# Three tiles' statistics and two normalisations placed among the evictions of a weight product

**Profiler page.** How to read it: one execution, slowest core, us unless ns; L and a number is a source line. 1 busy time by engine, 2 the same in 40 slices (tenths; PEclk the granted TensorE clock), 3 DMA queues, 4 the chain that set the end, 5 groups by cost and what they waited for, 6 DMA issues and landing times.

```text
span 1812.3 us, 29316 instructions; the slowest of 8 cores (1797.0 to 1812.3 us)
## 1 busy us (share of the span) xinstructions
PE 1616.0 (89%) x8816; PEld 774.1 (43%) x8816; DVE 1026.0 (57%) x1817; ACT 822.1 (45%) x1437; POOL 687.0 (38%) x780
## 2 busy tenths in 40 slices
PE   5899899999989989999969999799977999889994
PEld 2454455545444444444434444344433444434442
DVE  1675534444766665667755448464474554844666
ACT  4472314435444433434565446255443454544553
POOL 0000000004785876776604333534334343443334
PEclk9899999999999999999989999899988999999997
DMA  8592201205675775767863001500023000410004
GB/s 233 162 258 70 82 1 42 76 18 152 212 212 153 215 230 157 223 210 216 226 204 116 1 1 48 185 1 1 1 105 128 1 1 24 143 67 1 1 24 163
DMA packets 71670, 197.75 MB, mean 109 GB/s; under 512 B 15072, under 2 KB 15456, under 8 KB 71520
## 3 DMA queue, kind: packets, MB, share of 16 engines
q1 hardware_dynamic: 35808, 98.17, 17.1%
q0 software_dynamic: 31104, 80.94, 15.1%
q10 hardware_dynamic: 4608, 16.78, 3.3%
HBM read 142.46 MB, written 54.53 MB: 109 GB/s over the span
## 4 chain that ended last, share of the span: by engine, by line
PE 55%; DVE 17%; DMA 11%; issue 9%; POOL 4%; ACT 3%; DVEq 1%; ACTq 0%; SPq 0%; POOLq 0%
PE AV L695 8%; PE PQf L752 7%; PE PQf L775 5%; PE AV L618 5%; PE PQf L659 4%; PE AV L659 4%; PE AV L752 4%; DVE yA L1007 3%; PE AV L775 3%; PE PQf L650 2%; DMA sct<-scT 2%; DVE xr L998 2%; PE AV L650 2%; DMA wfs<-wst 2%; DVE xr L1007 2%
## 5 line engine op out<-in xcount | busy, mean ns | idle before, releaser
L695 PE MATMUL AV<-RK,ptr 128*128 128x512 bf16 x1056 | 264.2, 393 | 30.0 <-ACT xr L1210 29.1
L445 POOL DMA_DIRECT2D qwt<-qwT x96 | 58.4, 609 | 422.8 <-PE AV L695 422.8
L517 POOL TENSOR_TENSOR gTA<-yA 128x512 bf16<-128x512 f32 x96 | 99.6, 1040 | 233.2 <-ACT yA L1161 233.1
L517 POOL TENSOR_TENSOR gTB<-xr 128x512 bf16<-128x512 f32 x96 | 114.8, 1203 | 111.8 <-DVE xr L998 111.8
L695 PEld LDWEIGHTS AV<-RK,ptr 128*128 128x128 bf16 x1056 | 99.4, 100 | 131.6 <-issue 45.6
L1188 ACT COPY ptr<-PT 128x512 bf16<-128x512 bf16 (+3 forms) x144 | 77.9, 541 | 164.9 <-PE PT L684 164.7
L488 POOL TENSOR_TENSOR tw<-tw,sct 128x512 f32<-128x512 f32 x96 | 128.6, 1339 | 49.7 <-DMA sct<-scT 39.2
L752 PE MATMUL PQf<-hTbA,RK 128*128 128x512 bf16 x512 | 128.8, 400 | 3.5 <-ACT hTfB L1256 3.5
L659 PE MATMUL PQf<-RK,qT 128*128 128x512 bf16 (+2 forms) x528 | 124.6, 379 | 5.7 <-DVE qT L894 5.7
L998 DVE TENSOR_SCALAR xr<-PQf,b1c 128x512 f32<-128x512 f32 x64 | 47.3, 743 | 133.4 <-PE PQf L752 133.4
L752 PE MATMUL PQf<-hTbB,RK 128*128 128x512 bf16 x512 | 120.9, 379 | 0.0
(11 more groups left out here) (199 smaller groups left out, 3182.5 us busy)
## 6 DMA issues: line engine op xcount, KB each, us to landing
qwt<-qwT POOLq DMA_DIRECT2D x96, 256.0 KB, 4.9
sct<-scT POOLq DMA_DIRECT2D x96, 256.0 KB, 5.7
xr<-x ACTq DMA_DIRECT2D x32, 512.0 KB, 5.2
xr<-x SPq DMA_DIRECT2D x32, 512.0 KB, 5.8
x2s<-xr SPq DMA_DIRECT2D x32, 512.0 KB, 4.0
wfs<-wst POOLq DMA_DIRECT2D x48, 256.0 KB, 5.6
RK<-wfs SPq DMA_DIRECT2D x6, 2048.0 KB, 17.4
h0s<-x2nT SPq DMA_DIRECT2D x32, 256.0 KB, 5.4
```

Of the source, the lines that this page charges most:

```text
L517: g.tensor_tensor(out=sl(gT[e], m, 512), in0=ya, in1=ya, op=ALU.mult).then_inc(g_sq, 1)
L695: mm = t.matmul(AV1[:, h * 512:(h + 1) * 512], lhsT=ptr[:, (k % 2) * 512 + b * 128:(k % 2) * 512 + (b + 1) * 128], rhs=val(c, b, h), start ...
```

**Timings so far.**

| what | value |
|---|---|
| median of 3 runs | 1813.99 us (1810.3 to 1814.41) |
| the profiled execution | 1813.86 us |
| its span on the slowest core, core 7 | 1812.3 us |
| the spans of the eight cores | 1797.0 to 1812.3 us |
| busy share of the span: PE, DVE, ACT, POOL | 89%, 57%, 45%, 38% |
| chain that ended last: PE, DVE, DMA, issue | 55%, 17%, 11%, 9% |

**Task.**

```python
x = L0_attn_x                                  # (8, 4096, 1024), float32
x = x + layernorm(attn(layernorm(x)))          # one head of width 1024, causal
x = x + layernorm(ffn(layernorm(x)))
# attn: q, k, v = x@Wq, x@Wk, x@Wv; softmax(mask(q k^T) / 32) v @ Wo
# ffn, three times: y = gelu(LN(lin(h))); h = h + lin'(y)
# lin: weights dequantised from integers with scales per 16 columns, plus bias, plus a rank-32 term
```

**Patch.** The right half of the first weight product uses banks 0 to 5 only; its last two row blocks take banks 0 and 1 a second time. The two banks left over are the ones into which input tiles are transposed. TensorE transposes input tile 0 after row block 5 and input tile 1 after row block 7. VectorE takes the statistics of tiles 0, 1 and 2 after evictions 9, 11 and 13 (of 0 to 15), and normalises tiles 0 and 1 after the second and third of these. The loop of VectorE begins at `tt` = 3, and TensorE's transposes in its loop begin with tile 2. ScalarE's program is unchanged.

```diff
+PRE = 3
 # TensorE
+                def turn_x(k):
+                    bank = pt(pt_xa[k])
+                    t.wait_ge(v_xn, k + 1)
+                    for j in range(NJ):
+                        mm = t.transpose(sl(bank, j, 128), xn[:, (k % 2) * 1024 + j * 128:(k % 2) * 1024 + (j + 1) * 128],
+                                         ident[:])
+                    mm.then_inc(p_pt, 1)
                 t.wait_ge(a_wc, 24)
                 for m in range(NJ):
-                    t.wait_ge(v_wv, m + 1)
+                    t.wait_ge(v_wv, m + 1 if m < 6 else m + 3)
                     for j in range(NJ):
-                        mm = t.matmul(EIGHT[m], lhsT=wt(WVT, j, m), rhs=WOB[:, j * 1024 + 512:j * 1024 + 1024],
+                        mm = t.matmul(EIGHT[m % 6], lhsT=wt(WVT, j, m), rhs=WOB[:, j * 1024 + 512:j * 1024 + 1024],
                                       start=(j == 0), stop=(j == NJ - 1))
                     mm.then_inc(p_wv, 1)
+                    if m == 5:
+                        t.wait_ge(v_wv, 8)
+                        turn_x(0)
+                turn_x(1)
                 t.wait_ge(v_wv, 16)
                 for tt in range(NT + LA):
...
-                    if 1 <= tt <= NT:
-                        k = tt - 1
-                        bank = pt(pt_xa[k])
-                        t.wait_ge(v_xn, k + 1)
-                        for j in range(NJ):
-                            mm = t.transpose(...)
-                        mm.then_inc(p_pt, 1)
+                    if PRE <= tt <= NT:
+                        turn_x(tt - 1)
 # VectorE
+                def xstats(tt):
+                    k = tt % 4
+                    v.wait_ge(d_x[k], 16 * (tt // 4 + 1))
+                    x0 = k * 1024
+                    stats(tt, xr[:, x0:x0 + 512], xr[:, x0 + 512:x0 + 1024], mva).then_inc(v_sa, 1)
                 for o in range(16):
                     h, m = divmod(o, 8)
                     v.wait_ge(p_wv, o + 1)
                     v.tensor_copy(out=wvo[:, m * 1024 + h * 512:m * 1024 + (h + 1) * 512],
-                                  in_=EIGHT[m]).then_inc(v_wv, 1)
-                for tt in range(NT + LA):
+                                  in_=EIGHT[m % 6 if h else m]).then_inc(v_wv, 1)
+                    if o == 9:
+                        xstats(0)
+                    if o == 11:
+                        xstats(1)
+                        xnorm(0)
+                    if o == 13:
+                        xstats(2)
+                        xnorm(1)
+                for tt in range(PRE, NT + LA):
                     if tt < NT:
-                        k = tt % 4
-                        v.wait_ge(d_x[k], 16 * (tt // 4 + 1))
-                        x0 = k * 1024
-                        stats(tt, xr[:, x0:x0 + 512], xr[:, x0 + 512:x0 + 1024], mva).then_inc(v_sa, 1)
-                    if 1 <= tt <= NT:
+                        xstats(tt)
+                    if tt <= NT:
                         xnorm(tt - 1)
```

More of the change, by code:

```diff
@@ L622, in _ @@
                             mm.then_inc(p_vp, 1)
-                    if 1 <= tt <= NT:
-                        k = tt - 1
-                        bank = pt(pt_xa[k])
-                        t.wait_ge(v_xn, k + 1)
-                        for j in range(NJ):
-                            mm = t.transpose(sl(bank, j, 128), xn[:, (k % 2) * 1024 + j * 128:(k % 2) * 1024 + (j + 1) * 128],
-                                             ident[:])
-                        mm.then_inc(p_pt, 1)
+                    if PRE <= tt <= NT:
+                        turn_x(tt - 1)
                 def turn(n):
```

**Effect.** Run time stayed within half a per cent, down by 0.42%.

The changed kernel takes 1804.56 us (median of 7 runs) against 1813.99 us (median of 7 runs); the ratio is 0.9958, with a 95% interval of 0.9942 to 0.9973, which is 7.6 us less, from 4.9 to 10.5. Its profiled execution took 1804.22 us, with a span of 1802.7 us on the slowest core, core 6. The mean span of a core is then 1802.7 +- 0.9 us before (95% interval; 47 dies, from all the runs of this study) and 1795.1 +- 1.3 us after (14 dies): 7.6 us less.

The account below looks back on a forecast made before the run. Where the change acts, TensorE waits for VectorE, so what is cut before the first value projection leaves the path: 9.7 - 3.1 - 0.4, about 6.2 us saved from 1813.99 us; likeliest 1808.0 us, range 1803.5 to 1812.0.

Parts of the forecast that it names:

- VectorE's work in a row sets the first projection: Behind the first weight product TensorE waits for VectorE's statistics (1.51 us per tile) and normalisations (0.79 us); first projection at 62.38.
- 9.7 us become 3.1, and the last eviction comes 0.4 us later, so 6.2 us net: Last eviction to first value projection: one statistic, normalisation and transpose set remain, 3.1 for 9.7 us; eviction 0.4 us later.
- Six banks cost nothing: Right half of the first weight product: reusing banks costs no time, as they were evicted long before.
- The clock, left open between 1.2 us gained and 2 us lost: First value projection, 4.78 us, or 3.62 at full clock: its clock after the shorter idle time was left open.
- the two cases: TensorE's clock holds over the 2.7 us idle time, another 1.2 us gained; or falls and recovers late, 1 to 2 us lost.
- Loads of inputs and weights may return part of it: From 80 us, TensorE full and DMA engines at 0.97: input loads may return part of the gain, though also issued earlier.
- The strongest way to the other side: Earlier start runs into input and query/key weight loads; casts and second weight product wait, later stages misalign: 1817 us; slower 0.02.

**Why the prediction was right.**

The forecast was 1808.0 us, from 1803.5 to 1812.0, and faster by more than 0.3% as the likelier side (0.53, against 0.45 for within 0.3%); measured were 1804.56 us, a ratio of 0.9958 (0.9942 to 0.9973). The interval reaches just into the 0.3%, so that choice is borne out by its middle and not beyond doubt.

The main cause: before the change, VectorE did statistics and normalisations of the first three input tiles one after another behind the last eviction of the first weight product, while TensorE had nothing to do. The change moved three statistics and two normalisations into the time in which VectorE had been waiting for each bank, and the first value projection came 6.3 us sooner (21.01 to 14.69 us after the third row block of the product's right half, mean of the eight cores). The clock added about a microsecond.

- *VectorE's work in a row sets the first projection.* Shown. With the statistics alone moved, and eight banks and all transposes where they had been, the kernel was already 4.5 and 4.9 us ahead (two profiles) at the second weight product, of the 7.3 us of the whole change. The other 2.4 to 2.8 us come from the two normalisations with the transposes that follow them, and from TensorE's full clock, which five of the eight cores then kept. These weren't run apart from each other; in the timelines about 0.9 us of it lies in the first projection (4.92 to 4.03 us), which is the clock, and most of the rest in the stretch before it.
- *9.7 us become 3.1, and the last eviction comes 0.4 us later, so 6.2 us net.* Right in each term. From the first statistic behind the last eviction to the first projection it took 9.66 us before and 2.96 us after, each on the slowest core; the last eviction started 11.08 us after the third row block of the product's right half, where it had been 10.63; the product grew by 0.45 us, which is one set of transposes.
- *Six banks cost nothing.* Shown: with six banks alone the right half took 10.53 us against 10.52, and the ratio was 0.9988 (0.9932 to 1.0044).
- *The clock, left open between 1.2 us gained and 2 us lost.* It came out as a gain, 0.91 us as the mean of the cores in the first projection (4.94 to 4.03 us), and this the likeliest time had not counted. The shorter wait was estimated at 2.7 us and was 2.78; five cores kept the full clock over it and three lost it, so neither of the two cases came out alone. With TensorE kept busy in the old idle stretch and nothing else moved, the kernel before was 1.9 us ahead at the second weight product: that is all that the clock had to give there. Kept busy in the changed kernel, it gave 0.59 us more.
- *Loads of inputs and weights may return part of it.* They didn't. From the transposes after the first projection to the second weight product it was 66.79 us against 66.85. The loads start from events of the same chain and moved forward with it: from 40 to 60 us the DMA engines were busy 0.33 of the time where it had been 0.07 (means of the eight cores). Nor was there as little room as the forecast took from one core's share of 0.97 between 80 and 100 us: the mean of the eight cores was 0.89 there, and 0.91 after. The strongest way to the other side, 1817 us, rested on this and fell with it.
- *The difference between 1808.0 and 1804.56* has two parts. By the ratio the change is worth 7.6 us where the forecast took off about 6; the clock's 0.91 us, which the sum left out, accounts for part of that. The other 2 us lie in the start and are chance: the forecast began from a median of three runs, 1813.99 us, while six of the seven runs of the kernel before lie between 1808.65 and 1814.72 us with a mean of 1812.0 (the seventh took 1935.38).

The Trainium skill, in "TensorE: Matmul & The Clock Gate", Part 1, lists two states of TensorE's clock, a half rate of 1.2 GHz and a full rate of 2.4 GHz. The traces agree in this stretch: the granted clock of the kernel before was 0.50 from 56 to 60 us and 1.00 from 80 to 100 us (core 7). In the changed kernel the first projection's sixteen matmuls took 3.62 us at a granted clock of 1.00, and 5.30 us on a core where it was 0.57 on the mean of the first 4 us.

**What to carry to other kernels.**

When an engine evicts banks one by one and then has a serial job that the next stage waits for, put that job between the evictions, if the data for it are already there and the evictions are paced by another engine: here 6.1 us of work fitted into idle stretches of 1.03 us each, and delayed the last eviction by 0.45 us. Count what remains between the last eviction and the next stage's first matmul, not the amount moved. Before adding up the gain, look whether TensorE's idle time after the change still lets the clock fall (here 2.78 us did on three cores of eight), and measure the stretch on every core: a few microseconds are clear in the timelines where the whole kernel's time is not.

**What the hardware showed.**

In the changed kernel's profiled execution the same idle stretch of 2.78 us on TensorE, after the same work, cost three of eight cores the full clock and left it to the other five; a core that lost it needed 5.14 us from the first projection to the next transposes, one that kept it 3.45. With the statistics alone moved, two shorter waits on either side of sixteen transposes (1.67 and 2.10 us on core 7) lost it on all eight cores, in both profiled executions. So the length of one wait didn't settle here whether the clock fell. The loss didn't decide the kernel's time in that execution: its slowest core, core 6, was one that had kept the clock.

"TensorE: Matmul & The Clock Gate" of the Trainium skill says in Part 1 that the chip's watch on TensorE's activity isn't aligned to the kernel's start, so that the moment of a switch shifts between runs of one kernel. That fits three cores of eight in one execution; no run here shows the watch itself.
